# Two stretches of a fused graph and expert network rewritten as one program each, and token lists made by one-hot matmuls

## The edit

`sort_edges` goes away and `gat_tables` becomes one block that starts with the load of x1 in eight tiles and ends with the stores of keys and local rows: its layernorm works in two halves, its transposes and products share a ring of four banks, the scatters start with it, and the edges' keys are turned between the left products. `route` now starts in the banks of the weighted sum (`gat_sum` calls it as `tail`): ELU with ScalarE's Relu and Exp, statistics per tile, the second layernorm's variance from the first's, signs of the transposed banks by ScalarE with gamma and beta by column, and, in place of the scatter to HBM and the load back, one-hots of lane and lot multiplied into a list of tokens. The border between two parts that stood between the x1 load and the weight load is now ahead of the x1 load, and the one between `gat_sum` and the second layernorm is now behind `route`. The last block adds and stores tile by tile.

```diff
--- before.py
+++ after.py
...
-def gat_tables(nc, k, a, w, weights, att, xt, xl_t, nxr, final):
+def gat_tables(nc, k, a, att, total, x1, xn, xt, xl_t, nxr, keys_t, local_t, final):
...
+        H = NT // 2
...
...
+                shared = a["L1_gnn_att"].rearrange("(a h) c -> a (h c)", a=1).broadcast_to([P, D])
+                row = keys_t.rearrange("(a n) -> a n", a=1)
+                for h in range(2):
+                    for i in range(h * H, (h + 1) * H):
+                        sp.dma_start(x1[:, i, :], chunks(total)[:, i, :]).then_inc(x_in[h], 16)
+                sp.dma_start(w[:, 1, :, :], chunks(a["L1_gnn_W_r"])).then_inc(wr_in, 16)
+                for f in range(2):
+                    sp.dma_start(att[:, f, :], shared).then_inc(att_in, 16)
+                sp.dma_start(w[:, 0, :, :], chunks(a["L1_gnn_W_l"])).then_inc(wl_in, 16)
+                sp.wait_ge(guarded, 2)
+                sp.dma_start(row[:, 0:1], guard[:, 0:1]).then_inc(kept, 16)
+                sp.dma_start(row[:, EP + 1:EP + 2], guard[:, 1:2]).then_inc(kept, 16)
+                final.landed(sp)
+                sp.dma_start(both[:, :, :], final.table.rearrange("(p n) c -> p n c", p=P)).then_inc(sorted_in, 16)
+                sp.wait_ge(lined, 1)
+                for n in range(NT):
+                    if n == H:
+                        sp.wait_ge(keys_up, PIECES)
+                        sp.dma_start(keys_t[1:EP + 1].rearrange("(s n) -> s n", s=SEG), keyrow[:, :]).then_inc(kept, 16)
+                    if n == H + 2:
+                        sp.wait_ge(locals_up, PIECES)
+                        sp.dma_start(local_t.rearrange("(s n) -> s n", s=SEG), localrow[:, :]).then_inc(kept, 16)
+                    sp.wait_ge(lefted, n + 1)
+                    sp.dma_start(chunks(xl_t)[:, n, :], yl[:, n, :]).then_inc(stored, 16)
+                sp.wait_ge(stored, 16 * NT)
+                sp.wait_ge(kept, 64)
             @block.tensor
             def _(pe):
+                def turned(n):
+                    pe.wait_ge(normed, n + 1)
+                    def produce(bank):
+                        for c in range(KD):
+                            t = pe.transpose(bank[:, c * P:(c + 1) * P], xn[:, n, c * P:(c + 1) * P], k.ident[:, :])
+                        return t
+                    banks.make(pe, produce)
+                def table(n, f):
+                    banks.make(pe, lambda bank: accumulate(pe, bank[:, :], tile_terms(xt, w[:, f, :, :], n)))
+                def piece(q, what):
+                    def produce(bank):
+                        for i in range(4 * q, min(4 * q + 4, BS)):
+                            t = pe.transpose(bank[0:SEG, i % 4 * P:(i % 4 + 1) * P], what[:, i::BS], k.ident[:, :])
+                        return t
+                    banks.make(pe, produce)
+                for h in range(2):
+                    for n in range(h * H, (h + 1) * H):
+                        turned(n)
+                    if h == 0:
+                        pe.wait_ge(wr_in, 16)
+                    banks.emptied(pe, T_(h * H + H - 1) + 1)
+                    for n in range(h * H, (h + 1) * H):
+                        table(n, 1)
+                pe.wait_ge(folded, 1)
+                for i in range(NT):
+                    t = accumulate(pe, lin[:, i * H8:(i + 1) * H8], [(xt[:, c, i * P:(i + 1) * P], wal[:, c, :]) for c in range(KD)])
+                t.then_inc(summed, 1)
+                for n in range(NT):
+                    if n == H:
+                        pe.wait_ge(keyed, 1)
+                        for q in range(PIECES):
+                            piece(q, k.key)
+                    if n == H + 2:
+                        pe.wait_ge(located, 1)
+                        for q in range(PIECES):
+                            piece(q, k.local)
+                    table(n, 0)
 
...
+                norm(0)
+                norm(1)
+                dve.wait_ge(att_in, 32)
+                c.mark(dve.tensor_scalar(att[:, 1, :], att[:, 1, :], 0.8, None, ALU.mult))
+                c.then(dve.tensor_scalar(att[:, 0, :], att[:, 0, :], 0.2, None, ALU.mult))
+                dve.wait_ge(wl_in, 16)
+                c.then(dve.tensor_tensor(tmp[:, :, :], w[:, 0, :, :], att[:, 0, :].unsqueeze(1).broadcast_to([P, KD, D]), ALU.mult))
+                dve.tensor_reduce(wal[:, :, :].rearrange("p c h -> p (c h)"),
+                                  tmp[:, :, :].rearrange("p c (h e) -> p (c h) e", e=HC), AX.X, ALU.add).then_inc(folded, 1)
+                for n in range(H):
+                    split(n)
+                dve.wait_ge(normed, NT)
+                c.mark(dve.tensor_tensor(x1[:, :, :], x1[:, :, :], xn[:, :, :], ALU.add))
+                dve.wait_ge(sorted_in, 16)
+                c.mark(dve.tensor_copy(k.srcf[:, :], both[:, :, 0]))
+                c.then(dve.tensor_copy(k.key[:, :], both[:, :, 1]))
+                dve.sem_inc(keyed, 1)
...
+                dve.tensor_tensor(k.local[:, :], k.local[:, :], k.key[:, :], ALU.add).then_inc(located, 1)
+                for n in range(H, NT):
+                    split(n)
+                dve.wait_ge(steps, c.n)
...
+                up(K_, keyrow, keys_up)
+                up(G_, localrow, locals_up)
...
+        tail(acc)
...
+def route(nc, k, a, acc, x3, rest, xn, t1, sig, rows_t, slot_i, weight_i, token_i):
...
             @block.tensor
             def _(pe):
-                pe.wait_ge(signed, 1)
-                for i in range(NT):
-                    o = (i % 4) * (T + CL)
-                    t = accumulate(pe, sb_[i // 4][:, o:o + T + CL], [(st[:, c, i * P:(i + 1) * P], sig[:, c, :]) for c in range(KD)])
-                t.then_inc(scored, 1)
+                for h in range(2):
+                    pe.wait_ge(added, NT)
+                    pe.wait_ge(centred, H * (h + 1))
+                    for c in range(KD):
+                        for i in range(H):
+                            t = pe.transpose(bank[h * KD + c][:, i * P:(i + 1) * P], t1[:, h * H + i, c * P:(c + 1) * P], k.ident[:, :])
+                        t.then_inc(turned, 1)
+                for h in range(2):
+                    pe.wait_ge(signed, KD * (h + 1))
+                    for i in range(h * H, (h + 1) * H):
+                        o = (i % H) * (T + CL)
+                        t = accumulate(pe, bank[h][:, o:o + T + CL], [(st[:, c, i * P:(i + 1) * P], sig[:, c, :]) for c in range(KD)])
+                    t.then_inc(scored, 1)
                 pe.wait_ge(hot, 1)
+                t = accumulate(pe, tot[:, 0:T], [(k.ones_b[:, :], oneb[:, j, :]) for j in range(NT)])
+                t.then_inc(ranked, 1)
                 for i in range(NT):
                     t = accumulate(pe, rank[:, i * T:(i + 1) * T],
                                    [(k.ones_b[:, :], oneb[:, j, :]) for j in range(i)] + [(k.before_b[:, :], oneb[:, i, :])])
-                t = accumulate(pe, tot[:, 0:T], [(k.ones_b[:, :], oneb[:, j, :]) for j in range(NT)])
                 t.then_inc(ranked, 1)
+                pe.wait_ge(ended, 1)
+                pe.matmul(col[0:T, 0:1], end[0:1, :], k.ones[0:1, 0:1], start=True, stop=True).then_inc(colled, 1)
+                pe.wait_ge(passed, 1)
+                pe.matmul(tiles[:, 0:NBK], k.ones_b[0:T, :], past[:, :], start=True, stop=True).then_inc(tiled, 1)
+                pe.wait_ge(named_s, 1)
+                t = accumulate(pe, tokens[:, 0:NL], [(place[:, i, :], named[:, f, i, :]) for i in range(NT) for f in range(2)])
+                t.then_inc(listed, 1)
+            @block.scalar
+            def _(act):
+                for g in range(NG):
+                    act.activation(rest[:, g, :], bank[g][:, :], ACT.Relu, scale=-1.0).then_inc(reluv, 1)
+                    if g:
+                        act.wait_ge(reluv, g)
+                        act.activation(rest[:, g - 1, :], rest[:, g - 1, :], ACT.Exp, scale=-1.0).then_inc(exped, 1)
+                act.wait_ge(reluv, NG)
+                act.activation(rest[:, NG - 1, :], rest[:, NG - 1, :], ACT.Exp, scale=-1.0).then_inc(exped, 1)
+                act.wait_ge(var, 1)
+                act.activation(r[:, :], v[:, :], ACT.Sqrt).then_inc(rooted, 1)
+                act.wait_ge(var2, 1)
+                act.activation(r2[:, :], v2[:, :], ACT.Sqrt).then_inc(rooted2, 1)
+                act.wait_ge(scaled, 1)
+                for i in range(NT):
+                    act.activation(t1[:, i, :], x3[:, i, :], ACT.Identity, scale=rr[:, i:i + 1], bias=nmrr[:, i:i + 1]).then_inc(centred, 1)
+                act.wait_ge(loaded, 64)
+                for j in range(2 * KD):
+                    h, c = j // KD, j % KD
+                    act.wait_ge(turned, j + 1)
+                    act.activation(st[:, c, h * H * P:(h + 1) * H * P], bank[j][:, :], ACT.Sign, scale=gcol[:, c:c + 1], bias=bcol[:, c:c + 1]).then_inc(signed, 1)
+                for i in range(NT):
```

(124 more changed lines are left out.)

231 lines of the change are left out of this document (109 added, 122 removed).

## What the kernel has to compute

```python
x = x + _L0_ffn_ref(_layernorm(x)[None], ...)[0]      # experts, added into a table in HBM
xn = _layernorm(x)
x = x + _L1_gnn_ref(xn, edge_index, ...) + _L1_mix_ref(xn[None], ...)[0]
x = x + _L1_ffn_ref(_layernorm(x)[None], ...)[0]

# _L1_gnn_ref
x_l = (x @ W_l).reshape(n, H, C)
x_r = (x @ W_r).reshape(n, H, C)
m = leaky_relu(x_l[src] + x_r[dst], 0.2)
alpha = einsum('ehc,hc->eh', m, att)
w = segment_softmax(alpha, dst)
out = segment_sum(w[:, :, None] * x_l[src], dst)
return elu(out + bias) + x

# _L1_ffn_ref (its x is already a layernorm)
xn = (x - mu) * rsqrt(var + EPS) * gamma + beta
tile_sigs = sign(Wd.mean(axis=1))
cluster_sigs = sign(tile_sigs.reshape(C, TPC, D).mean(1))
in_sigs = sign(xn)
best_c = argmax(in_sigs @ cluster_sigs.T)
local_best = argmax(scores of the 8 tiles of cluster best_c)
tidx = best_c * TPC + local_best
h = sigmoid(einsum('nd,nhd->nh', xf, Wd[tidx]))
y = einsum('nh,ndh->nd', spline(h), Wu[tidx]) * scale[tidx]
return x + y
```

## The kernel as it stood

| | us |
|---|---|
| median of 3 runs (lowest, highest) | 2366.69 (2366.54, 2368.95) |
| the profiled execution | 2364.95 |
| its span in the profile | 2363.2 |
| VectorE busy (share) | 1630.3 (69%) |
| TensorE busy (share) | 1623.6 (69%) |
| GpSimd busy (share) | 1205.5 (51%) |
| ScalarE busy (share) | 784.5 (33%) |
| load of x1 issued | at 1022.20 |
| layernorm `ln2` starts on VectorE | at 1035.12 |
| first product of `gat_tables` | at 1059.54 |
| last scatter of the edge sort begins | at 1090.05 |
| final table's load issued | at 1131.46 |
| first load of the score stage | at 1156.18 |
| first ELU step after the weighted sum | at 1990.68 |
| second layernorm's statistics start | at 2021.80 |
| products by gamma, additions of beta | 4.91 and 4.91 |
| three sign passes of `route` | from 2050.94 to 2057.86 |
| token numbers copied to their place | at 2097.52 |

### One profiled run, no edit

The page is one execution under the profiler, slowest core; times in us unless marked ns, Lnnn a source line. Parts: engine busy times, 40 slices in busy tenths (PEclk is TensorE's granted clock), DMA queues, the critical chain, the costliest instruction groups (busy, mean ns, idle before and its releaser), DMA issues. The chain is left out here.

```text
span 2363.2 us, 26104 instructions
## 1 busy us (share of the span) xinstructions
PE 1623.6 (69%) x6780; PEld 849.5 (36%) x6781; DVE 1630.3 (69%) x2949; ACT 784.5 (33%) x3534; POOL 1205.5 (51%) x1117
## 2 busy tenths in 40 slices
PE   5897899699517999619488965781069996126552
PEld 2443344444415556315133442330024442123331
DVE  7969973877682212133489999985879998747775
ACT  5547745311301111001167777662000000014551
POOL 0087777830276777713277767650035552055652
PEclk9998999599658999859799999996569998557785
DMA  4000000000325567030488888875049994148883
GB/s 151 1 2 2 2 2 1 2 5 1 127 88 169 201 218 249 11 89 23 156 268 290 280 287 281 257 226 103 0 162 309 310 310 136 45 153 297 289 302 130
DMA packets 139858, 350.60 MB, mean 148 GB/s; under 512 B 36015, under 2 KB 36271, under 8 KB 139338
## 3 DMA queue, kind: packets, MB, share of 16 engines
q0 software_dynamic: 69760, 178.12, 25.0%
q1 hardware_dynamic: 69978, 171.09, 20.8%
HBM read 290.84 MB, written 58.28 MB: 148 GB/s over the span
## 5 line engine op out<-in xcount | busy, mean ns | idle before, releaser
L647 POOL DMA_INDIRECT edge_low<-final_low,l_low_at x264 | 305.5, 1157 | 186.9 <-DVE l_low_at L945 106.7
L466 POOL DMA_INDIRECT edge_final<-final_low,final_at_i x264 | 268.9, 1019 | 247.3 <-PEq L262 118.6
L1559 POOL DMA_INDIRECT score_left<-gat_left,k_src_i x272 | 297.4, 1093 | 146.3 <-DVE score_prod L1719 55.7
L1679 ACT ACTIVATE score_spare<-score_prod 128x65 f32<-128x65 f32 x1088 | 262.8, 243 | 72.4 <-DVE score_prod L1723 72.3
L1662 PE MATMUL score_z<-gats_nxr,score_hot 128*128 x816 | 203.4, 393 | 99.7 <-DVE score_prod L1719 90.3
L1875 POOL DMA_INDIRECT agg_left<-gat_left,k_src_i x136 | 134.6, 990 | 237.3 <-ACTq L1858 139.4
L1908 PE MATMUL agg_acc<-agg_wx,agg_to 128*128 128x512 f32 x544 | 235.8, 596 | 0.0
L1679 ACT ACTIVATION_READ_ACCUMULATOR score_spare<-score_prod 128x1 f32 x1088 | 203.4, 187 | 0.0
L1719 DVE TENSOR_TENSOR score_prod<-score_left,score_z 128x1024 f32<-128x1024 f32 x136 | 165.8, 1219 | 37.3 <-issue 22.4
L1888 DVE TENSOR_TENSOR agg_wx<-agg_left,gat_alpha 128x1024 f32<-128x1024 f32 x136 | 165.8, 1219 | 7.0 <-DMA agg_left<-gat_left,k_src_i 7.0
L1723 DVE TENSOR_TENSOR score_prod<-score_prod,gats_att 128x1024 f32<-128x1024 f32 x136 | 165.9, 1220 | 0.0
(11 more groups left out here) (557 smaller groups left out, 3235.0 us busy)
## 6 DMA issues: line engine op xcount, KB each, us to landing
gat_kept<-score_left SPq DMA_DIRECT2D x68, 520.0 KB, 4.3
agg_left<-gat_kept SPq DMA_DIRECT2D x68, 520.0 KB, 4.1
moew_w<-in_L_ffn_W SPq DMA_DIRECT2D x16, 2048.0 KB
sig_w<-in_tile_table SPq DMA_DIRECT2D x8, 2048.0 KB
score_row<-edge_local SPq DMA_DIRECT2D x34, 256.0 KB, 5.2
tile_out<-tile_y SPq DMA_DIRECT2D x24, 256.0 KB, 5.7
score_left<-gat_left,k_src_i POOLq DMA_INDIRECT x272, 4.7
edge_low<-final_low,l_low_at POOLq DMA_INDIRECT x264, 2.1
```

What stands on the lines that cost most here:

```text
L466: pool.indirect_dma_start(out=self.table, out_offset=bass.IndirectOffsetOnAxis(ap=self.at_i[:, c:c + 1], axis=0), in_=self.low[:, c, :], i ...
L647: pool.indirect_dma_start(out=low_t, out_offset=bass.IndirectOffsetOnAxis(ap=low_at[:, c:c + 1], axis=0), in_=low[:, c, :], in_offset=None ...
L1559: pool.indirect_dma_start(out=left[:, n % RING, u, :], out_offset=None, in_=table, in_offset=bass.IndirectOffsetOnAxis(ap=k.src_i[:, LOT * ...
L1679: i = act.activation(spare[:, h, :], prod[:, n % PRODS, 1, h, :], ACT.Copy, accum_out=alpha[:, out(n, 1)][:, h:h + 1])
```

## Expected

The prediction took a string of programs with all engines waiting at each close, two stretches counting fully towards the end: 2366.7 - 31 - 47 - 3 = 2285.7, predicted 2286 us, 8 times in 10 between 2270 and 2306 us.

## On the chip

The edit saved 4.2% of the run time.

The changed kernel takes 2264.84 us (median of 4 runs, 2261.18 to 2267.29) against 2366.61 us of the kernel before beside it: ratio 0.9578, 95% interval 0.9563 to 0.9592, 101.8 us less. That lies under the predicted range of 2270 to 2306 us. The profiled execution took 2261.18 us, span 2259.2 us.

A forecast was written before the change was run, and what follows sets the result against it.

The forecast's parts named there:

- the first stretch: From the x1 load to the score stage's first load, 134 us before: becomes PE's own sum, 31 us taken off.
- the sum for TensorE: Between x1 load and scores: 69 us products, 4 transposes, 7 keys and local rows, 3 cold clock, ending near 1121 us.
- the second stretch: From 1990.68 to 2097.70 us, 107 us, nearly all VectorE: 47 us remain as gain with the part border moved behind it.
- a cold clock: Between x1 load and scores, 3 us added to PE's row of products, transposes, keys and local rows.
- Part borders: Program borders moved ahead of the x1 load and behind the routing, forecast to cost 3 us each.
- Joining the ELU with the statistics: After the weighted sum: two statistics passes and program borders gone, about 14 us.
- the middle: In the routing: gamma and beta multiplications and sign passes no longer steps of the chain, about 20 us.
- the list and the compare: Routing's last 22 us (compare, reduction, token list wait) gone; small matmul, one-hots and 16 matmuls take about 6 us instead.
- Last block: At the kernel's end, one half's 2.29 us addition and store become row tiles: 3 us gained.
- The strongest way to the other side: 128 products at low clock (+55 us), strided gamma/beta loads plus handshakes over 30 us: 2372 us; slower by over 0.2%: 0.02.

## Looking back

### Why the kernel became faster, and by more than predicted

The prediction was 2286 us with 2270 to 2306 as range; the kernel took 2264.84 us, 101.8 us less than before, where 81 had been forecast (31 in the first stretch, 47 in the second, 3 at the end). The direction and all three places of the gain were right. Each of the terms was too small, and together they put the time outside the range: the sum for TensorE in the first stretch was mis-sized by 9.5 us, the second stretch gave 54.1 us, and at the end a step was missing, GpSimd's gather held up by a VectorE addition.

**The main cause.** Chains of short programs in which one engine worked and the others waited were laid over each other. Put back alone, the old first stretch (load, layernorm, transposes, tables, sort) brought the kernel to 2303.8 us, 39 us over; the old token list and compare to 2286.2 us, 21 us over; the old centring, scaling and signs to 2281.5 us, 17 us over; the old last block to 2278.5 us, 14 us over. In the timelines these four are 42.5, 18.7, 13.1 and 8.5 us, 83 of the 104 us between the profiled spans (2363.2 and 2259.2 us). Of the remainder, 15.6 us stand between the weighted sum and the second layernorm's factor (38.2 to 22.6 us), where the ELU and both layernorms' statistics were joined, and about 6 us in the routing's middle beyond what the old steps put back cost; both were read from the timelines and not isolated by a run.

**First stretch, predicted 31 us with 3 for the moved border taken off, measured 41.4 less 1.5.** The mechanism held: the stretch became TensorE's own row of work. The step that failed is its sum. It counted 69 us of products, 4 of transposes, 7 for the keys' and local rows and 3 for a cold clock, 83 us from 1038 us on, to 1121 us; by these figures the stretch would have shrunk by 35 us, 32 with the border, and 31 was taken off. Measured were 73.5 us from 1036.96: the products and the narrow matmuls took 66.7 us (the 69 us came from a window with a mean granted clock of 0.91 and so had a stretch at low clock in them already; the 3 us were counted twice), the second half's transposes with their hand-over 3 us (the first half's lie ahead of the first product), and each group of 17 transposes of the sort 2.02 us instead of 3.5: in the kernel before, where TensorE came to them from idling, they took 3.79 and 3.68 us at a granted clock of 0.50 and 0.53, and in the full row they ran at 1.00. Against these 9.5 us stand 3.1 us from the last product to the score stage, which the forecast left out. Two halves make the gain: the first product starts 16.0 us after the load's issue instead of 37.3, and the sort is out of the way (3.1 instead of 27.9 us from the last product to the scores). With only the sort put behind the tables, the kernel took 2290.1 us, and 27.8 instead of 3.1 us passed from the last product to the scores; net of the sort's work on TensorE that is 20 us.

**Part borders, predicted 3 us each.** Moving one ahead of the load cost 1.5 us and one behind the routing 1.0 us (token list to first gather 2.5 instead of 1.5 us). The forecast had taken the 3.2 us that VectorE idled at the old border for the price of the border alone.

**Second stretch, predicted 47 us, measured 54.1.** Joining the ELU with the statistics gave 15.6 us (14 forecast), the middle 20.9 (20 forecast), the list and the compare 18.7 (16 forecast); the border took 1.0 instead of 3. That the middle came out so near was partly luck: the forecast put its 20 us down to gamma, beta and the sign passes leaving the chain, and these steps put back alone cost 13.1 us. The term for the list and the compare was sized as 22 us of old work less 6 for the new; the new work added less, as 16 matmuls of 24 columns ran 0.60 us. The forecast did not see how the compare cost time: the chain went through GpSimd's scatters, and the first of them stood still under the compare (6.72 us with it, 1.00 us without). As both went, that did not change the sum.

**Last block, predicted 3 us, measured 8.6.** Here a step was missing. The smaller last addition (0.69 instead of 2.29 us) and store were counted; not counted was that the 4.42 us addition of x1 beside the first gather kept GpSimd from issuing it: 4.64 us, against 0.95 us in the changed kernel, where ScalarE had folded x1 in during the routing. With the old last block alone the gather took 4.64 us again, and the kernel's end from the first gather on 27.0 instead of 18.5 us. The part that was counted was too small as well: the smaller addition and store gave 3.9 us there (1.6 and 2.3).

**The strongest way to the other side** was TensorE at the low clock for all 128 wide products and slow column loads of gamma and beta. The granted clock was 1.00 in three of the four windows of the first stretch from the first product on, and 0.77 in the one with the narrow matmuls. ScalarE did not wait for the column loads: its sign passes followed its centring at 1977.72 us without a gap, as those loads had been issued by 1951.3 us. Neither part happened.

### What to carry to other kernels

Where a row of blocks has one busy engine in each, add up the row of the engine with the most work and start it as early as its first operand allows; what the other engines do, a sort here, then costs only its share on that engine (4.6 us instead of about 25). When adding up that engine's row, check whether a window taken as the measure has the low clock in it already, and time small groups from the same instruction at the clock they will get. Before reading a gap on GpSimd as its own, look at what VectorE ran in those microseconds: a long instruction with two SBUF inputs in front of indirect DMAs can cost its own length once more, on GpSimd's row, even where VectorE itself is not waited for.

### What the runs showed of the hardware that was not expected

In these kernels a VectorE instruction with two SBUF inputs holds up GpSimd's next indirect DMA until it ends: 6.72 us beside a compare of 6.56 us, 4.64 us beside an addition of 4.42 us, 1.00 and 0.95 us without them, and 0.96 to 0.97 us beside a reduction of 6.55 us with one input. The changed kernel's own first stretch has it too, 2.73 us beside a product of 2.29 us:

```profile
1041.42 2.73 POOL L466 DMA_INDIRECT edge_final<-final_low,final_at_i  x1 [0.30 <-issue]
```

The DMA's row ended 0.8 to 0.9 us after the VectorE instruction in each case. One input is not a safe sign by itself: the scatter before this one, issued beside four tensor_scalar passes of 0.5 us with one wide input each, took 1.62 us and also ended 0.8 us after the last of them.

The kernel's same first stretch took 92.4 to 96.1 us in five executions (the changed kernel and the four that differ from it only behind this stretch): in the slowest two, the window of the narrow matmuls (1070 to 1085 us) had a granted clock of 0.54 and 0.60, against 0.77 in the other three, and the narrow matmuls took 11.4 and 11.5 us, against 8.4 to 8.6 us.
